# Reordering remainders, a spread sum, an application and gate logits in a fused gated-delta and ternary feed-forward kernel

**Profile.** The page is one execution under the profiler, slowest core; times in us unless marked ns, Lnnn a source line. Parts: engine busy times, 40 slices in busy tenths (PEclk is TensorE's granted clock), DMA queues, the critical chain, the costliest instruction groups (busy, mean ns, idle before and its releaser), DMA issues.

```text
span 310.7 us, 7351 instructions
## 1 busy us (share of the span) xinstructions
PE 303.8 (98%) x2604; PEld 216.6 (70%) x2604; DVE 255.2 (82%) x555; ACT 186.1 (60%) x414; POOL 182.5 (59%) x424
## 2 busy tenths in 40 slices
PE   7999999999999999999999999999999999999996
PEld 5999788874545444478788644778876448888885
DVE  6888999999989999999787979497777845459985
ACT  3678898879876463636556454365655405776450
POOL 7298805589980486995475896753467302755400
PEclk9999999999999999999999999999999999999999
DMA  7999910477784307530000049100000790000004
GB/s 181 355 392 390 409 72 2 65 144 94 141 108 81 70 18 135 104 117 2 2 4 1 2 92 212 70 2 2 3 2 0 111 230 34 3 0 2 3 0 135
DMA packets 55412, 29.43 MB, mean 95 GB/s; under 512 B 46800, under 2 KB 48336, under 8 KB 55376
## 3 DMA queue, kind: packets, MB, share of 16 engines
q1 hardware_dynamic: 55056, 28.97, 37.0%
q10 hardware_dynamic: 320, 0.00, 0.1%
HBM read 13.89 MB, written 4.19 MB: 58 GB/s over the span
## 4 chain that ended last, share of the span: by engine, by line
PE 77%; DVE 12%; POOL 5%; issue 4%; ACT 1%; DVEq 0%; POOLq 0%; ACTq 0%
PE ffn L1895 23%; PE pd L1895 8%; PE ffn L1613 7%; PE pd L1810 6%; PE ffn L1810 6%; PE ffn L1781 6%; PE pd L1638 4%; PE lev L1703 3%; PE lev L1824 3%; PE ffn L1601 2%; PE lev L1661 2%; DVE sc L1273 2%; PE oc L1824 1%; DVE X L1211 1%; PE ffn L1627 1%
## 5 line engine op out<-in xcount | busy, mean ns | idle before, releaser
L1895 PE MATMUL ffn<-w_nat,w12T 128*128 128x256 f16 x468 | 63.8, 273 | 0.2 <-DVE q L1460 0.2
L1895 PEld LDWEIGHTS ffn<-w_nat,w12T 128*128 128x128 f16 x468 | 45.0, 98 | 10.7 <-issue 2.6
L697 POOL TENSOR_TENSOR xnT<-xnT,q 128x256 f32<-128x256 f32 x28 | 21.9, 781 | 37.3 <-ACT xnT L1030 26.7
L1781 PE MATMUL ffn<-w_nat,w12T 128*128 128x512 f16 x176 | 39.2, 379 | 0.2 <-DVE xnT L1419 0.2
L1810 PE MATMUL ffn<-w3T,w_nat 128*128 128x512 f16 x176 | 38.6, 379 | 0.0
L1895 PE MATMUL ffn<-w_nat 128*128 128x256 f16 x216 | 32.4, 273 | 0.0
L1810 PEld LDWEIGHTS ffn<-w3T,w_nat 128*128 128x128 f16 x176 | 17.2, 98 | 20.6 <-issue 0.6
L1781 PEld LDWEIGHTS ffn<-w_nat,w12T 128*128 128x128 f16 x176 | 16.8, 98 | 20.7 <-issue 1.5
L1460 DVE SCALAR_TENSOR_TENSOR q<-ffn,w_nat 128x256 f32<-128x256 f32 x33 | 14.0, 423 | 17.3 <-PE ffn L1895 16.9
L1895 PE MATMUL pd<-w_nat 128*128 128x256 f16 x180 | 27.0, 273 | 0.0
L1613 PE MATMUL ffn<-xnT,w_proj 128*128 128x256 f32 x112 | 25.7, 383 | 0.7 <-issue 0.7
(11 more groups left out here) (243 smaller groups left out, 715.8 us busy)
## 6 DMA issues: line engine op xcount, KB each, us to landing
x_sb<-in_L_attn_x_dram SPq DMA_DIRECT2D x16, 256.0 KB, 7.4
out_dram<-x_sb SPq DMA_DIRECT2D x15, 256.0 KB, 2.6
w_nat<-in_L_ffn_w_dram SPq DMA_DIRECT2D x2, 1536.0 KB, 13.2
w_nat<-in_L_ffn_w_dram SPq DMA_DIRECT2D x2, 1408.0 KB, 14.7
w_nat<-in_L_ffn_w_dram SPq DMA_DIRECT2D x2, 1280.0 KB, 13.2
w_proj<-in_L_attn_Wv_dram SPq DMA_DIRECT2D x1, 256.0 KB, 5.1
wo<-in_L_attn_Wo_dram SPq DMA_DIRECT2D x1, 256.0 KB, 13.9
out_dram<-x_sb SPq DMA_DIRECT2D x2, 128.0 KB, 1.7
```

Of the source, the lines that this page charges most:

```text
L697: nc.gpsimd.tensor_tensor(hid_f32(g, u)[:, HP:2 * HP], sig[:, u % 2, HP:2 * HP], up[:, u % 2, HP:2 * HP], ALU.mult).then_inc(pool_hid, 1)
L1781: done = nc.tensor.matmul(bank[n % 3][:, :], w12T[:, a * DT + t, u * P:(u + 1) * P], xT(g)[:, part, t, :], start=t == 0 and part == 0, sto ...
L1895: done = nc.tensor.matmul(out[:, 0:HP], weights[:, t, u * P:(u + 1) * P], tokens[:, part, t, :], start=first and t == 0 and part == 0, sto ...
```

**Starting point.**

- median of 3 runs: 312.69 us (312.44 to 312.79)
- the profiled execution's own time: 312.53 us
- its span: 310.7 us
- TensorE (PE) busy: 303.8 us, 98% of the span
- VectorE (DVE) busy: 255.2 us, 82%
- ScalarE (ACT) busy: 186.1 us, 60%
- GpSimd (POOL) busy: 182.5 us, 59%
- granted TensorE clock: 9 (90% or more) in every slice
- group 0: first gate matmul: 66.67 us
- group 0: factors of chunk 2 begin on DVE (L1211): 74.19 us
- group 0: down projection begins (L1810): 114.39 us
- group 0: last high half (ACT L971): 115.56 us, for 0.63 us

**Task.**

```python
# x: (2, 1024, 512) fp32; K = 64, V = 128, H = 1408
def layernorm(x): return (x - mean(x)) / sqrt(var(x) + 1e-5)

def gated_delta(x):                       # over time steps t
    q, k, v = x @ Wq, x @ Wk, x @ Wv
    beta  = sigmoid(x @ Wb + bb)          # (b, t, K)
    delta = softplus(x @ Wd + bd)         # (b, t, K)
    S = beta[t][:, None] * S + delta[t][:, None] * outer(k[t], v[t])
    o[t] = q[t] @ S
    return o @ Wo

def quantize(w):                          # ternary
    gamma = mean(abs(w))
    return clip(round(w / (gamma + 1e-8)), -1, 1)

def ffn(x):
    x1, x2 = x @ quantize(w1).T, x @ quantize(w2).T
    return (sigmoid(x1) * x2) @ quantize(w3).T

x = x + gated_delta(layernorm(x))
x = x + ffn(layernorm(x))
```

**Modification.** Five things move. The first remainder of chunks 0 and 1 that GpSimd computed was that of batch 0; it now computes batch 1's, and the vector engine batch 0's, for chunk 0 at an earlier place in its list. The spread sum of the third weight is issued after unit 2 of group 0 rather than after unit 1. The application of chunk 2's second normalisation is placed at unit 8 rather than 7. The first instruction of a chunk's gates on GpSimd (the decay logit with its bias, clipped at zero) becomes a function of its own, and runs for chunk 0 before the normalisation of chunk 2, and for chunks 4 and 5 at the first unit of group 0's down projection. Chunk 1's z is projected batch by batch, each waiting only for its own turned tile.

```diff
+    POOL_LO = (1, 1)
...
         DVE_NEXT_FAST = {"chain0": (0, 5), "chain1": (0, 5), "masks": (2, 7), "state": (4, 8.5), "resid": (5, 11),
-                         "norm2": (6, 11), "apply": (7, 12), "sums": (None, 12), "xlo": (9, 12), "xloS": (None, 12)}
+                         "norm2": (6, 11), "apply": (8, 12), "sums": (None, 12), "xlo": (9, 12), "xloS": (None, 12)}
...
+        EARLY_POS = (0, 4, 5)
...
+            def decay_logit(c):
+
                 pool.wait_ge(z_copied, c + 1)
                 pool.wait_ge(bias_in, 64)
-                nc.gpsimd.tensor_scalar(s.z_pos, kept(c, 2, 3), bias[:, 1:2], 0.0, ALU.add, ALU.max)
+                nc.gpsimd.tensor_scalar(scratch(c).z_pos, kept(c, 2, 3), bias[:, 1:2], 0.0, ALU.add, ALU.max)
+
+            def gates(c):
+
+                s = scratch(c)
+                if c not in EARLY_POS:
+                    decay_logit(c)
                 pool.wait_ge(z_ready, c + 1)
...
-                pool.wait_ge(xhi_ready, B * c + 1)
-                nc.gpsimd.tensor_tensor(halves(c)[:, 0, 1, :], xn2(0), halves(c)[:, 0, 0, :],
-                                        ALU.subtract).then_inc(xlo0_ready, 1)
+                b = POOL_LO[c]
+                pool.wait_ge(xhi_ready, B * c + b + 1)
+                nc.gpsimd.tensor_tensor(halves(c)[:, b, 1, :], xn2(b), halves(c)[:, b, 0, :],
+                                        ALU.subtract).then_inc((xlo0_ready, xlo1_ready)[b], 1)
...
+            decay_logit(0)
             norm(2)
             gates(0)
...
             for u in range(UNITS):
+                if u == HT:
+                    pool.wait_ge(quantised3, HT)
+                    pool.wait_ge(quantised12, HT)
+                    for c in EARLY_POS[1:]:
+                        decay_logit(c)
...
-                    dve.wait_ge(xhi_ready, B * c + 2)
-                    nc.vector.tensor_tensor(halves(c)[:, 1, 1, :], xn2(1), halves(c)[:, 1, 0, :],
-                                            ALU.subtract).then_inc(xlo1_ready, 1)
+                    b = 1 - POOL_LO[c]
+                    dve.wait_ge(xhi_ready, B * c + b + 1)
+                    nc.vector.tensor_tensor(halves(c)[:, b, 1, :], xn2(b), halves(c)[:, b, 0, :],
+                                            ALU.subtract).then_inc((xlo0_ready, xlo1_ready)[b], 1)
...
             attn("norm2", 1)
+            attn("xlo", 0)
             round12(0)
             quick_norm2(1)
             apply(7)
-            attn("xlo", 0)
             attn("apply", 1)
...
-            project_z(1)
+            project_z_of(1, 0)
+            project_z_of(1, 1)
...
-                    if g == 0 and u == 1:
+                    if g == 0 and u == 2:
                         spread(1)
```

More of the change, by code:

```diff
@@ L592, in norm @@
                                         ALU.mult, ALU.mult).then_inc(rstd_ready, 1)
+            def decay_logit(c):
+                pool.wait_ge(z_copied, c + 1)
+                pool.wait_ge(bias_in, 64)
+                nc.gpsimd.tensor_scalar(scratch(c).z_pos, kept(c, 2, 3), bias[:, 1:2], 0.0, ALU.add, ALU.max)
             def gates(c):
                 s = scratch(c)
-                pool.wait_ge(z_copied, c + 1)
-                pool.wait_ge(bias_in, 64)
-                nc.gpsimd.tensor_scalar(s.z_pos, kept(c, 2, 3), bias[:, 1:2], 0.0, ALU.add, ALU.max)
+                if c not in EARLY_POS:
+                    decay_logit(c)
                 pool.wait_ge(z_ready, c + 1)
```

**Estimate beforehand.** TensorE, busy 303.8 of 310.7 us, was taken to set the time. With TensorE's own terms at 0.0 us, the later chain decided: +0.4 us less 0.2 us from front and spread, giving 312.9 us, range 311.6 to 314.0 us.

**Outcome.** The kernel now needs 1.5% more time.

The changed kernel takes 317.34 us (median of 4 runs, 316.35 to 317.64) against 312.64 us before: a ratio of 1.0146, with a 95% interval of 1.0128 to 1.0163. The profiled execution took 317.43 us, with a span of 315.3 us, 4.6 us more than before.

The account below looks back on a forecast made before the run.

Parts of the forecast that it names:

- The swap of the first remainders: At the front: chunk 0's earlier remainder pushes VectorE's apply of chunk 7 back, counted within a gain of 0.1 us.
- the front: Before group 0: chunk 1's z by batch fills part of 0.7 us of gaps; with apply of chunk 7 later, gains 0.1 us.
- The later application: Chunk 2's application, one hidden product later: removes a 0.2 us wait, but stalls the down projection about 0.8 us.
- the added length of the chain: From chunk 2's application through GpSimd's sums and the last hidden product to the normalisation: about 1.2 us longer.
- The spread sum of the third weight, issued one unit later: In group 0: removes a 0.5 us wait, but TensorE then waits for chunk 2's factors; gains 0.1 us.
- Chunk 1's z batch by batch: Before L1613: fills part of two gaps of 0.7 us in all, with twice as many, narrower matmuls.
- The early decay logits: Chunk 4's logits computed ahead: 0.79 us out of the chain before the levels, leaving it 0.4 us later.
- The sum: Whole kernel: the chain decides, +0.4 us less 0.2 us from front and spread, giving 312.9 us.

**Why the prediction was wrong.**

**The main cause was missed altogether.** The kernel went from 312.64 to 317.34 us because one subtraction of VectorE, the fp16 remainder of the third hidden product of group 0, was in flight for 6.80 us instead of 1.17 us. It was held off until all eight roundings of w3 that GpSimd ran back to back (6.63 us) had ended. The state update behind it came late, TensorE stood still for 3.74 us before chunk 2's output projection, its granted clock fell to 0.50 (1.2 instead of 2.4 GHz), and that projection took 3.55 instead of 1.88 us: 5.41 us together, of which 4.6 us of the span were left at the end. With GpSimd made to pause after its first rounding until that remainder was done, and the whole change in, the remainder took 0.97 us and the kernel 313.88 us. The prediction looked only at the waits that TensorE already had; this one came where it had none.

**The swap of the first remainders was counted as nearly nothing.** The prediction put it with the front's 0.1 us, as a little delay of VectorE's application of chunk 7. What it does besides is to let GpSimd wait for batch 1's high half where it had waited for batch 0's: its remainder of chunk 1 began at 61.79 instead of 60.75 us, and it finished chunk 2's factors 0.43 us later (the last product starts at 72.16 instead of 71.73 us). With the remainders back on their old engines and place, and the rest of the change in, the kernel took 312.93 us. And that delay is all it takes: the kernel before, with one extra GpSimd product of 0.39 us at 73 us and nothing of the change, took 317.89 us, with the remainder at 6.84 us. This is the step that failed: the swap stood in the sum only as part of a 0.1 us term in the front, and GpSimd's delay by it, which cost 4.4 us, had no term at all.

**How the two engines meet.** The Trainium skill, "SBUF — State Buffer", section "Who interferes with whom", says that a VectorE instruction with two inputs in SBUF contends with a GpSimd instruction that reads SBUF, and that whoever issues first has the port pair for the whole instruction. The traces agree that the subtraction, which has two such inputs, waits for a rounding: with the pause it began when the one rounding in flight ended. By that rule alone it would wait for the one rounding in flight, and these take 0.79 to 0.90 us each; measured were all eight, in five kernels, and the measurement decides. Why one row lets the subtraction in and another does not stays open.

**The clock.** TensorE had stood idle for 3.74 us and had just begun the projection when its granted clock fell (0.93 on average from 94 to 95 us, 0.50 from 95 to 98 us). The Trainium skill, "TensorE: Matmul & The Clock Gate", section "What's actually happening", names 1.2 GHz as the clock of the idle state, and the trace agrees with its 0.50. The prediction had no term for it; it was 1.67 us here.

**The later application: mechanism right, size too large.** The prediction said that applying chunk 2's normalisation one unit later makes the chain through GpSimd's sums and the last hidden product 1.2 us longer and stops the down projection for 0.8 us, while the 0.2 us wait for a hidden product goes. With the swap undone, the sums ended 0.82 us later (113.93 against 113.11 us), the down projection stopped for 0.55 us, and the 0.2 us wait was gone. The term that was too large is the added length of the chain. In the changed kernel itself TensorE came 5 us late to that place and had no wait there.

**The spread sum of the third weight, issued one unit later: about right, and swallowed.** It was said to bring 0.1 us, since TensorE would then wait for chunk 2's factors. With the swap undone it did: the 0.5 us wait for the absolute sum became one of 0.52 us for the factors, and unit 3 began at 79.41 instead of 79.50 us. In the changed kernel, whose factors are later, that wait is 0.89 us and unit 3 began at 79.47 us.

**Chunk 1's z batch by batch: a gap was put in the wrong place.** The prediction said that projecting chunk 1's z (its q, k and gate logits) batch by batch fills part of two gaps of 0.7 us in all, and brings 0.1 us with the rest of the front. Only 0.18 us of these gaps lies ahead of chunk 1's z, in the kernel before at 14.66 us. It is gone, and those matmuls began at 14.47 us, but the next full projection began at 20.96 instead of 20.85 us: nothing was left. The other gap lies ahead of the last chunk's z, before the change and with the swap alone undone:

```profile
61.35 3.69 PE L1613 MATMUL ffn<-xnT,w_proj 128*128 128x256 f32 x16 [0.54 <-issue]
```

```profile
61.33 3.69 PE L1628 MATMUL ffn<-xnT,w_proj 128*128 128x256 f32 x16 [0.54 <-issue]
```

With the swap in, it is gone, and TensorE began group 0 at 66.41 us instead of 66.68 us; with the swap undone it began at 66.69 us. So it was the swap that brought the front 0.27 us, which the longer wait for chunk 2's factors then swallowed.

**The early decay logits: they made up for a later normalisation, and no more.** The prediction said that computing chunk 4's decay logits ahead takes 0.79 us out of a chain that is 1.2 us longer, so that its factors are 0.4 us later. With the swap undone, GpSimd's last step of the normalisation ahead of them began 0.74 us later (122.97 against 122.23 us) and the factors ended 0.21 us later (135.43 against 135.22 us). The 0.4 us wait for them is gone because TensorE, which had lost 0.55 us in the down projection, came later itself: those levels began at 135.48 instead of 135.27 us.

**The sum.** 312.9 us were predicted for the whole, and 312.93 us were measured without the swap (ratio 1.0007, 0.9997 to 1.0016). That the two agree so closely is in part luck, as the stop in the down projection (0.55 us, not 0.8), the delay of the factors (0.21 us, not 0.4) and the front (nothing, not 0.1) all missed and partly cancel. The swap's 4.4 us on top were not in it.

**What to carry to other kernels.**

A row of back-to-back GpSimd instructions that read SBUF can hold a two-input VectorE instruction for as long as the whole row lasts, so such a row beside a VectorE stage with little slack is a risk of its full length, even where the profile shows the two engines taking turns. Look for the longest such row near the critical path, and break it with a real wait on the other engine's progress; a satisfied one did nothing here. A change that moves GpSimd by 0.4 us should be looked at at every such meeting, also 13 us later.

**What the runs showed of the hardware that was not expected.**

- The hold is all or nothing: 0.77 to 1.19 us in five kernels and 6.80 to 7.20 us in five, with nothing between. The distance between the remainder and the row's start does not decide: at 0.34 us it got in (the kernel before with two extra GpSimd products), at 0.36 us it was held.
- What went with it in every kernel is the remainder before it, 4 us earlier. Where that had waited for GpSimd (0.99 to 1.00 us), the third got in at a boundary between two roundings; where it had run freely (0.68 us) and a small GpSimd copy had waited instead (0.72 to 0.73 us, against 0.18 us where nothing disturbed it), the third was held, unless GpSimd paused. Why this should matter was not found out, and it was not tried alone; that the earlier meeting sets it is only a correlation over ten kernels.
- In the run with the pause, the fourth remainder came 0.37 us into a rounding of the unbroken rest of the row (87.81 against 87.44 us) and still got in (0.98 us). The remainder before it was one that had waited (0.97 us), as in the kernels where the third got in. So a row does not always hold VectorE off.
